# A count matrix added up by accumulating indirect DMAs in place of sorted cell units, with most payload scatters moved beside the convolutions

### What does this kernel compute?

```python
h = relu(layernorm(x)); x = x + L0(h)   # three GCN convolutions
h = relu(layernorm(x)); x = x + L1(h)   # two GCN convolutions
h = relu(layernorm(x)); x = x + L2(h)   # edge network, mean over src, MLPs
h = relu(layernorm(x)); x = x + L3(h)   # two-head attention, softmax over src
# _gcn_conv, for L0 and L1:
h = x @ W
norm = deg_inv_sqrt[src] * deg_inv_sqrt[dst]
msg = h[src] * norm[:, None]
out = jax.ops.segment_sum(msg, dst, num_segments=n)
return out + b
```

### What does the change do?

The cell ranking, the records of cells, their scatter and the units are gone. SyncE loads the source and destination numbers of 1,024 edges as rows; VectorE turns them into bits of plus and minus one; TensorE multiplies them so that equal pairs stand out, and VectorE reduces each 128 by 1,024 product to the count of equal pairs up to and past an edge's own tile. The first edge of each equal set within 1,024 gets the count and the address of its pair in the matrix, the others a trash address. GpSimd adds 8 tiles of such counts (a batch) to the matrix in DRAM with accumulating indirect DMAs and waits for all 8 before the next batch. The matrix is filled with zeros first. Of the 204 groups of eight payload scatters, 40 run beside the second histogram and 164 beside the convolutions, 6 to each of the six steps ("duos") of a convolution.

```diff
+SD = 16
+NBLK = NBS * SD + SD - 2
...
+W = 8
+TRIO = 3 * W
+TRIOS = CE // TRIO
+BATCHES = CE // W
+GROUPS = CE // U
+BITS = 32
+G_RANK = 40
+G_CONV = G_RANK
+PER_DUO = 6
...
-        rec_a = nc.dram_tensor("rec_a", (ASLOTS, RD), F32).ap()
-        unit_cell = nc.dram_tensor("unit_cell", (P, NUB), F32).ap()
-        adj = nc.dram_tensor("adj", (NCELL + 4, P, BLK), F32).ap()
+        adj = nc.dram_tensor("adj", (NBLK, P, BLK), F32).ap()
...
+        def conv_groups(k, duo):
+
+            first = G_CONV + PER_DUO * (k * DUOS + duo)
+            return range(first, min(first + PER_DUO, GROUPS))
...
+            def load_rows(i, j, r):
+                for b in range(3):
+                    at = bass.ds(i * (2 * TRIO * P) + (j * TRIO + b * W) * P, W * P)
+                    for n in range(2):
+                        sp.dma_start(rows_i[r][b * BITS + n * 16:b * BITS + n * 16 + 13, :],
+                                     rows_of[n][:, at].to_broadcast([13, W * P])).then_inc(s_rows[r], 16)
...
-            for key, table in ((0, rec_a), (1, rec_src)):
-                with pool.Fori(0, EI) as i:
-                    for q in range(2):
-                        hold(pool, a_ring[key], i * 2 + (q + 1))
-                        for u in range(U):
-                            src = gat64[q][:, u, 0:RD] if key == 0 else pay[:, q, u, :]
-                            nc.gpsimd.indirect_dma_start(
-                                table, bass.IndirectOffsetOnAxis(ring_i[:, q, u:u + 1], 0), src, None,
-                                bounds_check=(SLOTS if key else ASLOTS) - 1, oob_is_err=False).then_inc(d_scat[key][q], 16)
...
+            counts = adj.rearrange("c p (x o) -> (c p x) o", o=1)
+
+            def record(q, u):
+                nc.gpsimd.indirect_dma_start(
+                    rec_src, bass.IndirectOffsetOnAxis(ring_i[:, q, u:u + 1], 0), pay[:, q, u, :], None,
+                    bounds_check=SLOTS - 1, oob_is_err=False).then_inc(d_scat[q], 16)
+
+            def group(number, q):
+                hold(pool, a_ring, number + 1)
+                for u in range(U):
+                    record(q, u)
+
+            def batch(i, b):
+                if b % 3 == 0:
+                    hold(pool, v_put, i * 8 + (b // 3 + 1))
+                for t in range(W):
+                    c = b % 3 * W + t
+                    nc.gpsimd.indirect_dma_start(
+                        counts, bass.IndirectOffsetOnAxis(put_at[:, b // 3 % 4, c:c + 1], 0), put_n[:, b // 3 % 4, c:c + 1], None,
+                        compute_op=ALU.add).then_inc(d_put, 16)
+                pool.wait_ge(d_put, i * (24 * W * 16) + (b + 1) * W * 16)
+                pool.sem_inc(p_put, 1)
+
+            pool.wait_ge(s_filled, 16)
+            with pool.Fori(0, G_RANK // 2) as i:
                 for q in range(2):
-                    pool.wait_ge(d_scat[key][q], EI * 16 * U)
+                    group(i * 2 + q, q)
+            pool.wait_ge(s_blank, 16 * (NBS + 1))
+            with pool.Fori(0, BATCHES // 24) as i:
+                for b in range(24):
+                    batch(i, b)
+            for b in range(12):
+                batch(BATCHES // 24, b)
+            with pool.Fori(G_CONV // 2, GROUPS // 2) as i:
+                for q in range(2):
+                    group(i * 2 + q, q)
+            for q in range(2):
+                pool.wait_ge(d_scat[q], EI * 16 * U)
...
+            for s in range(NBS):
+                act.dma_start(adj[s * SD:s * SD + NBD].rearrange("d p x -> p d x"), blank.unsqueeze(1).to_broadcast([P, NBD, BLK]))\
+                    .then_inc(s_blank, 16)
...
+                    for g in conv_groups(k, n):
+                        next_record(g // 2, g % 2, more=g + 2 < GROUPS)
...
+                            for g in conv_groups(k, duo)[part * PER_DUO // (PART - 1):(part + 1) * PER_DUO // (PART - 1)]:
+                                edge_terms(g // 2, g % 2)
...
+            def same_edges():
+                def tile(i, n):
+                    trio, t = n // TRIO, n % W
+                    rows = bits[trio % 2][n % TRIO // W * BITS:(n % TRIO // W + 1) * BITS]
+                    if n % TRIO == 0:
+                        pe.wait_ge(v_bits, i * 8 + (trio + 1))
+                    pe.wait_ge(v_same, i * (8 * TRIO) + (n + 1))
                     for half in range(2):
-                        for t in range(UT):
-                            last = mm(bank[2 * q + half][:, 0:ND], s_oh[:, q, t, half * P:(half + 1) * P], d_oh[:, q, t, :],
-                                      start=t == 0, stop=t == UT - 1)
-                    last.then_inc(p_unit, 1)
-
-                def edge_terms(i, q):
-                    pe.wait_ge(d_attr[q], i * 48 + 48)
-                    for b in range(4):
-                        pe.wait_ge(a_pre, i * 8 + (q * 4 + b + 1))
-                        for j in range(2):
-                            at = attr_in[q][:, (2 * b + j) * P:(2 * b + j + 1) * P]
-                            last = mm(bank[4 + b][:, j * (RW - S5):(j + 1) * (RW - S5)], at, w_ew[:], start=True, stop=True)
-                        last.then_inc(p_pre, 1)
-
-                pe.wait_ge(v_ones, 1)
-                pe.wait_ge(d_w5, 48)
-                with pe.Fori(0, PRE_LOOPS) as i:
-                    for q in range(2):
-                        edge_terms(i, q)
-                        for n in range(PRE_UNITS // 2):
-                            unit(i, PRE_UNITS, q * (PRE_UNITS // 2) + n)
-                with pe.Fori(PRE_LOOPS * PRE_UNITS // 2, NU // 2) as i:
-                    for n in range(2):
-                        unit(i, 2, n)
-
-            pe.sem_inc(p_unit, 1)
+                        mm(bank[2 * (n % 2) + half], rows[:, t * P:(t + 1) * P], rows[:, half * 512:(half + 1) * 512],
+                           start=True, stop=half != t // 4)
+                    mm(same[n % 2][:, t * P:(t + 1) * P], ident16[:], later16[:], start=False, stop=True).then_inc(p_same, 1)
...
+                def prepare(i, k):
+                    r = k % 2
+                    dve.wait_ge(s_rows[r], i * 192 + (k // 2 + 1) * 96)
+                    v.tensor_scalar(rows_i[r], rows_i[r], bit_mask[0:3 * BITS, 0:1], None, ALU.bitwise_and).then_inc(v_and, 1)
+                    dve.wait_ge(v_and, i * 4 + (k + 1))
+                    v.tensor_scalar(bits[r], rows_i[r], bit_scale[0:3 * BITS, 0:1], 1.0, ALU.mult, ALU.subtract).then_inc(v_bits, 1)
+
+                def count(i, k, n):
+                    t, r, c = n % W, k % 2, n
+                    no = k * TRIO + n
+                    seen, out_ = same[no % 2], junk[no % 2]
+                    dve.wait_ge(p_same, i * (4 * TRIO) + (no + 1))
+                    dve.wait_ge(v_same, i * (4 * TRIO) + (no + 1))
+                    last = v.tensor_scalar(out_[:, 0:(t + 1) * P], seen[:, 0:(t + 1) * P], THR, 0.0, ALU.max, ALU.add,
+                                           accum_out=s_upto[r][:, c:c + 1])
+                    if t < W - 1:
+                        last = v.tensor_scalar(out_[:, (t + 1) * P:W * P], seen[:, (t + 1) * P:W * P], THR, 0.0, ALU.max, ALU.add,
+                                               accum_out=s_past[r][:, c:c + 1])
+                    last.then_inc(v_same, 1)
+
+                def place(i, k):
+                    r = k % 2
+                    post.base, post.n = i * 36 + k * 9, 0
+                    dve.wait_ge(v_same, i * (4 * TRIO) + ((k + 1) * TRIO + 2))
+                    post(v.scalar_tensor_tensor(excess, s_upto[r], 64.0, upto_base, ALU.mult, ALU.subtract))
+                    post(v.tensor_scalar(own, excess, 7, None, ALU.arith_shift_right))
+                    post(v.tensor_scalar(excess, excess, P - 1, None, ALU.bitwise_and))
+                    post(v.tensor_tensor(past, s_past[r], past_base, ALU.subtract))
+                    post(v.tensor_tensor(past_any, past, excess, ALU.add))
+                    post(v.tensor_scalar(first, past_any, 0.0, -1.0, ALU.is_equal, ALU.mult))
+                    post(v.tensor_tensor(elsewhere, trash, key_a[:, bass.ds(i * (4 * TRIO) + k * TRIO, TRIO)], ALU.bitwise_xor))
+                    post(v.tensor_tensor(elsewhere, elsewhere, first, ALU.bitwise_and))
+                    dve.wait_ge(p_put, i * 12 + (k + 1) * 3)
+                    post(v.tensor_copy(put_n[:, k], own))
+                    v.tensor_tensor(put_at[:, k], elsewhere, trash, ALU.bitwise_xor).then_inc(v_put, 1)
+
+                dve.sem_inc(v_same, 2)
+                prepare(0, 0)
+                with dve.Fori(0, TRIOS // 4) as i:
+                    for k in range(4):
+                        prepare(i, k + 1)
+                        for n in range(TRIO):
+                            count(i, k, n)
+                        place(i, k)
...
-                    build_adjacency()
-                    pe.wait_ge(v_unit, NU + 2)
+                    same_edges()
```

(134 more changed lines are left out.)

365 lines of the change are left out of this document (95 added, 270 removed).

### What did one profiled run look like?

One profiled execution on the slowest core, in us unless ns is written; L12 is line 12 of the kernel. 1 busy time (PEld: TensorE's weight loads), 2 busy tenths in 40 slices (PEclk: granted clock), 3 DMA queues, 4 the chain that ended last, 5 costly groups with the idle time before them and its releaser, 6 DMA issues.

```text
span 17147.3 us, 219391 instructions
## 1 busy us (share of the span) xinstructions
PE 10186.0 (59%) x45450; PEld 7238.5 (42%) x45451; DVE 9378.4 (55%) x24371; ACT 2528.2 (15%) x5528; POOL 9129.7 (53%) x8463
## 2 busy tenths in 40 slices
PE   6665063003777776577776666666666664666665
PEld 4232042002333332133333666664666664555555
DVE  8998896004999999000001333333333335777786
ACT  0000000001111110000001222222222221222222
POOL 0001887776666663000002777773777775777774
PEclk9766555556888887788887555555555555555555
DMA  7000000003787776999896333333333335555555
GB/s 300 1 1 1 1 1 2 1 1 114 282 284 281 282 282 257 260 369 372 328 376 228 102 102 101 102 98 51 101 100 102 102 97 107 155 156 155 151 155 106
DMA packets 1410631, 2600.28 MB, mean 152 GB/s; under 512 B 712680, under 2 KB 755803, under 8 KB 1382231
## 3 DMA queue, kind: packets, MB, share of 16 engines
q1 hardware_dynamic: 1088166, 2189.38, 37.0%
q0 software_dynamic: 270336, 344.32, 9.5%
q10 hardware_dynamic: 51762, 62.89, 1.4%
HBM read 1752.06 MB, written 845.19 MB: 151 GB/s over the span
## 4 chain that ended last, share of the span: by engine, by line
POOL 27%; issue 24%; DMA 16%; PE 14%; DVE 14%; DVEq 3%; SPq 1%; ACT 1%; POOLq 0%; ACTq 0%
POOL gat L639 20%; DMA arena<-adj 7%; POOL rec_a L626 7%; PE bank L1011 5%; DMA hs<-b_row 3%; DVE gat L1512 3%; DMA acc<-b_row 3%; DVE onehot L1512 2%; PE bank L1065 2%; PE bank L1075 2%; DMA b_row<-acc 2%; DVE acc L1493 2%; DVE acc L1491 1%; PE bank L918 1%; DVE onehot_t L1307 1%
## 5 line engine op out<-in xcount | busy, mean ns | idle before, releaser
L639 POOL DMA_INDIRECT gat<-q_table,ring_i x3456 | 3585.3, 1037 | 3985.8 <-DVE ring_i L1563 2935.1
L626 POOL DMA_INDIRECT rec_a<-gat,ring_i x1632 | 1910.1, 1170 | 1735.6 <-ACT gat L693 1237.3
L1147 PE MATMUL bank<-onehot_t,onehot 128*128 128x64 f32 x6912 | 1584.9, 424 | 1592.8 <-DVE acc L1594 1044.6
L647 POOL DMA_INDIRECT arena<-h_table,ring_i x1728 | 1999.0, 1157 | 780.4 <-issue 523.2
L1147 PEld LDWEIGHTS bank<-onehot_t,onehot 128*128 128x128 f32 x6912 | 1506.9, 330 | 1670.0 <-DVE acc L1594 925.2
L626 POOL DMA_INDIRECT rec_src<-pay,ring_i x1632 | 1631.4, 1000 | 931.9 <-issue 468.1
L1065 PE MATMUL bank<-acc 128*128 128x512 f16 x4528 | 1488.7, 467 | 825.5 <-DVE acc L1493 813.8
L1011 PE MATMUL bank<-arena,hs 128*64 128x512 f32 x5880 | 1492.5, 668 | 653.1 <-DMA arena<-adj 651.9
L1137 PE MATMUL bank<-hs,arena 128*128 x6912 | 1564.5, 421 | 110.9 <-ACT arena L823 110.9
L1137 PEld LDWEIGHTS bank<-hs,arena 128*128 128x128 f32 x6912 | 1525.5, 333 | 113.0 <-issue 113.0
L1574 DVE TENSOR_TENSOR gat<-gat,arena 128x512 f32<-128x512 f32 x432 | 303.7, 703 | 1846.6 <-DMA gat<-q_table,ring_i 1846.6
(11 more groups left out here) (306 smaller groups left out, 16626.3 us busy)
## 6 DMA issues: line engine op xcount, KB each, us to landing
arena<-adj SPq DMA_DIRECT2D x300, 2560.0 KB, 14.6
adj<-gat SPq DMA_DIRECT2D x566, 512.0 KB
adj<-onehot SPq DMA_DIRECT2D x566, 512.0 KB
arena<-rec_src SPq DMA_DIRECT2D x432, 552.0 KB, 3.8
rec_src<-pay SPq DMA_DIRECT2D x1, 119232.0 KB, 320.9
arena<-lo_row SPq DMA_DIRECT2D x432, 256.0 KB, 4.1
hs<-b_row SPq DMA_DIRECT2D x108, 1024.0 KB, 5.2
acc<-b_row SPq DMA_DIRECT2D x108, 1024.0 KB, 5.0
```

The lines of the kernel that those rows point to most:

```text
L626: nc.gpsimd.indirect_dma_start(table, bass.IndirectOffsetOnAxis(ring_i[:, q, u:u + 1], 0), src, None, bounds_check=(SLOTS if key else ASLO ...
L639: nc.gpsimd.indirect_dma_start(gat4[n][:, u, :], None, q_table[k], bass.IndirectOffsetOnAxis(ring_i[:, n, u:u + 1], 0)).then_inc(l_gat[n], 16)
L647: nc.gpsimd.indirect_dma_start(gat8[n][:, u, :], None, h_table, bass.IndirectOffsetOnAxis(ring_i[:, n, u:u + 1], 0)).then_inc(t_gat[n], 16)
L1147: last = mm(bank[6 + n % 2][:, u // 2 * D:(u // 2 + 1) * D], onehot[:, n % 2, u, :], msg[n % 2][:, u, :], start=u % 2 == 0, stop=u % 2 == 1)
```

### How long did it take before?

| what | value |
|---|---|
| time of the profiled execution / its span | 17149.05 us / 17147.3 us |
| busy: PE, DVE, ACT, POOL | 10186.0, 9378.4, 2528.2, 9129.7 us |
| first convolution table load (SyncE, L525) | at 6892.14 us |
| DVE L1377, L1379, L1376, L1336 (rank by source) busy | 177.3, 96.3, 60.5, 93.7 us |
| DVE L1397, L1395 (both histograms) busy | 500.4, 232.1 us |
| POOL L626 rec_a, 1,632 scatters | 1910.1 us, mean 1170 ns, landing 2.5 us after issue |
| POOL L626 rec_src, 1,632 scatters | 1631.4 us, mean 1000 ns |
| POOL scatters from 3200 to 3400 us / 2200 to 2400 us | 157 / 124 |
| TensorE L1075 (payload terms), 4400 to 4600 us, 16 groups | MATMUL 23.0 and 19.1 us, LDWEIGHTS 23.9 and 19.1 us |
| writes from 0 to 330 us (both fills) | 127.29 MB at 99.4% of the DMA engines |

### What was expected?

VectorE's pair counts (2960 us from 1500) were to bound the count stage and DMA the convolutions (4520 to 7230); with 7917 us behind that gives 15150, 15200 with loose ends, range 14850 to 16050 in 8 of 10 cases.

### What happened to the run time?

Change in run time: -8.7%.

The changed kernel takes 15648.35 us (median of 4 runs, 15648.0 to 15650.32) against 17131.24 us: a ratio of 0.9135, 95% interval 0.9119 to 0.915, or 1483 us less. The forecast was 15200 us, in a range of 14850 to 16050.

The account below looks back on a forecast made before the run.

Parts of the forecast that it names:

- the forecast's 560 and 370 us: Before the count stage: key preparation and rank about 560 us, histogram 0 about 370, ahead of histogram 1 with 320 payload scatters.
- The step that failed: Count stage: VectorE's pair counts bound it, 43.5 us per three batches, 2960 us for 68, with GpSimd's 2600 us hidden beneath.
- The forecast's sum for GpSimd: Count stage: 8 x 1.28 us and a landing of 2.5, 12.8 us a batch, 2600 us in all.
- The landing: Count stage: after a batch's eight scatters GpSimd needs 2.5 us for them to land.
- VectorE's term: Count stage: a pair count 1.63 us, 39 us per three batches, 43.5 with bits and placing, 2960 us for 68.
- the forecast's slope and fixed cost: Pair count of 1,024 columns in two reductions: slope between 558 and 1912 ns gives 1061 ns, plus 1.9 times 0.3 us.
- The forecast's shares: Convolutions: 130 scatters and 16 attribute loads took 14.5% and 9.2% of 200 us, 2.9 us of all DMA engines a group.
- the 4 us a group: Convolutions: TensorE adds 4 us for each group of eight payload scatters; 164 groups lengthen the DMA-bound stage by 480 us.
- loose ends: Whole kernel: unspecified additions that raise the summed 15150 us to the forecast 15200.
- The feared way out: Count stage: GpSimd at 2.47 us a scatter, landing 5, takes 5050 us, kernel 17250; slower by over 0.2% had chance 0.04.

### Why the range held and the forecast was 448 us too low

The forecast was 15200 us with a range of 14850 to 16050, and 15648 us were measured. The range held, although the step that sets the length of the longest new stage failed.

**What gained the time: shown by the traces.** The convolutions start at 4967 us instead of 7037. The ranking by cell, the scatter of its records and the 1,132 cell units are gone, and a count stage of 3488 us stands in their place, begun at 1460 us. From those 2070 us come off 482 us by which the convolutions grew and 124 us for reading the payload's table. That read stood before the convolutions earlier and now stands alone behind them.

**The start of the count stage.** The forecast summed key preparation, the rank by source and two histograms, the second tied to 320 payload scatters, to 1500 us. It was 1460 us. The 320 payload scatters began at 890 us, 40 earlier than the forecast's 560 and 370 us for what stands before them add up to (930), and took 487 us instead of 500; GpSimd then stood idle for 83 us until VectorE had written the first addresses.

**The step that failed: what bounds the count stage.** A batch is eight scatters, each of which adds 128 counts to the matrix in DRAM. The forecast took VectorE, which prepares counts and addresses, as the limit, at 43.5 us per three batches, with GpSimd hidden beneath it at 12.8 us a batch. It was the other way round. GpSimd needed 17.1 us a batch, 51 us for three, while VectorE was the faster and waited 874 us in all for GpSimd to free the ring of addresses. Its own pace shows in the first 230 us of the stage, where it still ran ahead (window of the changed kernel; busy time and count of PE, PEld, DVE, ACT, POOL). It executed 652 instructions in 230 us, and three batches take 102 by the code, which makes 36 us for three.

```profile
1470.00:1700.00 230.00, 189.75 (x464) 35.17 (x463) 213.72 (x652) 0.00 (x0) 166.59 (x108) 1.00 0.22 9
```

The stage took 3488 us, 528 more than the 2960 forecast. This is the whole miss and a little more. The forecast's sum for GpSimd had two terms, eight scatters and a landing:

- The adding scatter, which was mis-sized. The sum used 1.28 us from scatter to scatter, as the plain scatters of the kernel before showed. An adding one holds GpSimd for 1.54 us and needs 1.85 us from start to start. It does so as well where VectorE is idle, which this line of the changed kernel shows (4770 to 4925 us, VectorE finished; from 2000 to 4600 us, with VectorE at work, the mean was 1549 ns): the cause is not contention between the two.

```profile
L613 POOL DMA_INDIRECT adj<-put_n,put_at x73 | 112.7, 1544 | 42.2 <-issue 23.9 <-DMA adj<-put_n,put_at 18.3
```

With the addition left out and nothing else changed, the scatter took 0.97 us, the stage 2484 us and the kernel 14648 us. That is the main cause of the miss: the addition costs 1004 us of stage. Of these 476 did not show in the miss, because the forecast had the stage at 2960 us, by VectorE, and not at the 2484 that plain scatters need. The forecast of 2600 us for GpSimd's part is near 2484 too: the sum was right for a plain scatter and was used for one that adds. The Trainium skill ("Perfetto Trace Analysis", section "DMA Instruction — SWDGE (GPSIMD)") says that the interval shown for such an instruction ends when its descriptors are generated and not when the data have moved. The trace agrees in so far as GpSimd is busy for 1.54 us and starts the next addition 0.30 us later, while an addition lands 3.0 us after its issue. By the Trainium skill's "DMA: Bandwidth & Descriptors", section "SWDGE vs HWDGE vs iDMA", a DMA that accumulates per element can be issued by GpSimd alone; no run here tried another engine.

- The landing. Here the forecast was near: 2.5 us were assumed, and a batch of 17.1 us less eight times 1.85 leaves 2.3. With overlapping batches, added in turn to two matrices of which the convolutions read the first, the stage lost 447 us, 2.2 us a batch, and the kernel took 15215 us. In the changed kernel nothing is put into that wait, so it stands in line 204 times.

VectorE's term was mis-sized too, upward: three batches took 36 us, not 43.5. By the forecast's slope and fixed cost a reduction over 1024 columns is 1.28 us; it took 1.22 (2000 to 4600 us), which explains only a part.

```profile
L1395 DVE TENSOR_SCALAR_CACHE_REDUCE onehot<-same 128x1024 bf16<-128x1024 f32 x151 | 184.4, 1221 | 0.0
```

This second error was luck for the number. An estimate: at 36 us for three batches VectorE needs 2450 us for all 68 groups of three, the stage would have been forecast at GpSimd's 2600 and the kernel at 15200 less 360, 14840 us, which is 808 below the measured time and not 448.

**The convolutions.** Forecast were some 480 us more, by the share of the DMA engines that payload groups took earlier, and a stage of 2710 us from 4520 to 7230 (2210 and 480 are 2690; the recorded times are 20 us wider). Measured were 482 more and 2675. The mechanism shows in the queues of the changed kernel (4967 to 7643 us: packets, MB, share of the 16 engines):

```profile
q0 software_dynamic: 41984, 91.51, 9.9%
q10 hardware_dynamic: 37908, 49.13, 6.6%
```

In 2676 us these shares are 265 us of all engines for the scatters and 177 for the attribute loads. The forecast's shares come to 293 and 186. With the attribute loads and TensorE's payload terms left out they took 2448 us (one run), and with no payload work beside them 2266 and 2269. So of the 482 us about 180 are the scatters (2448 less 2267), 227 the loads and terms together, and 74 have nothing to do with the payload: they remain when it is elsewhere. The forecast had no term for those 74 and nothing in its sum for the 4 us a group that it named for TensorE, and it had an excess in the scatters. These cancel, so that 480 met 482 is in part luck. What the terms cost alone stays open: TensorE waited 203 us for ScalarE to take terms out of its banks in the changed kernel, while it waited 501 us for the matrix instead of 652.

Most of the 74 us lie at the ends of the five convolutions. There VectorE waited for TensorE's last product, in the kernel before 52.6 us in all and with the payload between the batches 108.4, which is 56 us more:

```profile
DVE attr_t L1533 <- PE bank L1030: 52.6, 5, 11.8
```

```profile
DVE h_wide L1448 <- PE bank L1014: 108.4, 5, 24.3
```

**What stays behind.** The forecast kept 7917 us for the later layers. They took 7880; the 37 us less were not traced. But it forgot the table read, which needs the last payload scatter. It used to be part of the stretch before the convolutions (it held up the first load of the matrix for 129 us) and now the later layers wait 124 us for it after them.

The account of the miss: 447 us later start of the convolutions (528 by the count stage, less 40 by its start and 41 by what follows it: the forecast's 1500 and 2960 are 4460, it had the convolutions start 60 us later without naming them, and 19 were measured), 35 less for them, 124 for the read, 37 less behind, less the 50 that the forecast had added for loose ends: 449.

**The feared way out.** The forecast priced the kernel at 17250 us if GpSimd were slowed to 2.47 us a scatter by VectorE, with a landing of 5 us. It was slowed by the addition instead, to 1.85 us, and an addition landed in 3.0 us. VectorE had no part in that: 1549 ns with it at work and 1544 with it idle.

**The placement of the payload.** With the 164 later groups between the batches and TensorE's order kept free of waits, the kernel took 16606 us: 957 us more than beside the convolutions. Beside the convolutions they cost no time on GpSimd, which was idle there, but 408 us of the convolutions. Between the batches they add 1358 us to an engine that is already the limit, and the convolutions give back only those 408. With TensorE's payload terms directly after the tiles of the same batch it was 17526 us. There the terms of a group waited, in TensorE's order, for GpSimd to free one of two payload buffers, and the tiles of the next batch, which VectorE and then GpSimd needed, waited behind them. Moving the terms two batches later in that order, with all else the same, took away 916 of the 933 us that GpSimd had waited for addresses.

### What carries over to other kernels?

Price an indirect DMA by its own kind: GpSimd's time per scatter was 0.97 us plain and 1.54 us adding, and no row of the kernel before, which has no additions, shows that. Before two engines are called "one hidden beneath the other", ask by how much the hidden one may be mis-sized, here by a seventh (2600 against 2960 us), before it becomes the limit. Where one engine feeds another, keep work that waits for the second out of the way of what the second waits for: moving each group's terms two batches down TensorE's stream was worth 920 us.

### What did the runs show of the hardware?

- An adding scatter of 128 elements of 4 bytes made 144 packets and held the queue's share of the DMA engines at 18.8% for 93 in 200 us; the plain one made 32 packets, and 133 of them in 200 us took 1.6%. GpSimd's instruction took 1.54 us against 0.96. The longer instruction goes with more packets; what GpSimd does inside it the runs do not show.
- The four smaller loads at the end of each convolution landed in 7.1 us (median of the 20) before. They needed 14.1 us in the kernel with the payload between the batches, and 18.5 in the changed kernel. (In the changed kernel the trace has the landing of 5 of the 20.) That fits with 56 of the 74 us that no payload explains lying at the ends of the convolutions. The matrix lies with 16 blocks in a row instead of 13 there, which may be the cause. This was not tried. The landing times of these loads in the kernel with the payload between the batches:

```profile
DMA to landing us min/median/max: 10.7/14.1/20.1
```
